# Scores and turning products of the attention in pairs: two row tiles of scores in one slot, two turning products in the next

### What does this kernel compute?

```python
attn = jnp.einsum('bhnd,bhmd->bhnm', q, k)
attn = jnp.einsum('bhnm,hg->bgnm', attn, w_l) + b_l[None, :, None, None]
attn = jax.nn.softmax(attn, axis=-1)
attn = jnp.einsum('bhnm,hg->bgnm', attn, w_w) + b_w[None, :, None, None]
out = jnp.einsum('bhnm,bhmd->bnhd', attn, v).reshape(Bq, Nq, Cq)
return out @ w_proj + b_proj
```

### What does the change do?

TensorE's slots are counted over all sequences as k = 27 b + r. In an even slot it does the scores of tiles k and k + 1 and no turning product; in an odd slot it does the turning products of tiles k - 4 and k - 3 and no scores. The other work of the slots stays where it was, and so do the orders of all other engines. The number of products is the same.

```diff
                 for r in range(RT):
                     if r in between:
                         between[r]()
-                    if this:
-                        scores(b, r, odd)
-                    for bb, q in lagging(b, r, LAG_T, prev, this):
-                        mix_turn(bb, q)
+
+                    k = b * RT + r
+                    for i in (k, k + 1) if k % 2 == 0 else ():
+                        if i < B * RT:
+                            scores(i // RT, i % RT, i // RT % 2)
+                    for i in (k - LAG_T - 1, k - LAG_T) if k % 2 else ():
+                        if 0 <= i < B * RT:
+                            mix_turn(i // RT, i % RT)
                     for bb, p, s in value_steps(b, r, prev, this):
                         av(bb, p, s, bb % 2)
```

### Where does the old version spend its time?

One profiled execution on the slowest core, in us unless ns is written; L12 is line 12 of the kernel. 1 busy time (PEld: TensorE's weight loads), 2 busy tenths in 40 slices (PEclk: granted clock), 3 DMA queues, 4 the chain that ended last, 5 costly groups with the idle time before them and its releaser, 6 DMA issues.

```text
span 2888.7 us, 70385 instructions
## 1 busy us (share of the span) xinstructions
PE 2498.8 (87%) x21633; PEld 2271.9 (79%) x21634; DVE 1493.1 (52%) x5132; ACT 1677.9 (58%) x4940; POOL 1611.5 (56%) x1788
## 2 busy tenths in 40 slices
PE   0121799999999999999999999983999999999998
PEld 0011799898998889989898988982888888888887
DVE  6873656566565655656566565645333333333332
ACT  0121778778787777877778787764333333333333
POOL 1377456666666666666666666642444444444444
PEclk9999999999999999999999999995999999999999
DMA  3221000000010000000000000016222222222222
GB/s 104 82 66 47 9 17 21 17 23 17 17 23 14 23 17 18 23 15 22 17 22 19 17 21 17 21 42 225 38 36 38 35 36 37 36 37 35 38 35 31
DMA packets 124243, 101.69 MB, mean 35 GB/s; under 512 B 48387, under 2 KB 113136, under 8 KB 123872
## 3 DMA queue, kind: packets, MB, share of 16 engines
q0 software_dynamic: 42032, 41.71, 8.8%
q1 hardware_dynamic: 81968, 56.83, 7.0%
HBM read 59.15 MB, written 39.05 MB: 34 GB/s over the span
## 4 chain that ended last, share of the span: by engine, by line
PE 71%; ACT 11%; issue 6%; POOL 4%; SPq 3%; DVE 2%; DMA 2%; ACTq 0%; POOLq 0%; DVEq 0%
PE bank L1118 17%; PE bank L992 13%; PE bank L981 13%; PE bank L1134 9%; PE bank L1006 5%; ACT prob L810 4%; PE bank L959 3%; PE bank L1016 3%; PE bank L1127 3%; SPq L438 3%; POOL xs L579 3%; ACT wz L816 2%; ACT pT L824 2%; PE bank L968 1%; ACT qh L805 1%
## 5 line engine op out<-in xcount | busy, mean ns | idle before, releaser
L981 PE MATMUL bank<-kT,qh 128*120 128x262 f32 x4320 | 733.7, 300 | 15.2 <-DVE qh L1263 7.7
L992 PE MATMUL bank<-wz,prob 121*88 121x120 f32 x5184 | 678.7, 266 | 36.3 <-ACT wz L816 28.7
L992 PEld LDWEIGHTS bank<-wz,prob 121*88 121x88 f32 x5184 | 584.7, 156 | 69.2 <-ACT wz L816 69.2
L1287 DVE TENSOR_REDUCE nmax<-bank 120x1 f32<-120x262 f32 x864 | 367.9, 426 | 458.9 <-PE bank L981 447.5
L981 PEld LDWEIGHTS bank<-kT,qh 128*120 128x120 f32 x4320 | 570.3, 184 | 41.9 <-issue 41.7
L824 ACT ACTIVATE pT<-bank 88x360 f32<-88x360 f32 (+1 forms) x864 | 402.2, 466 | 304.5 <-PE bank L992 302.3
L618 POOL TENSOR_TENSOR q_full<-qs,late 128x840 f32<-128x840 f32 (+1 forms) x256 | 403.2, 1596 | 190.0 <-DVE qh L1263 161.2
L1118 PE MATMUL bank<-wgu,x_hi 128*128 x1242 | 464.6, 428 | 1.5 <-DVE x_lo L1483 1.4
L899 ACT ACTIVATE sg<-bank 128x256 f32<-128x256 f32 x414 | 159.2, 384 | 522.0 <-PE bank L1118 522.0
L810 ACT ACTIVATE prob<-bank,nmax 120x262 f32<-120x262 f32 x864 | 406.2, 470 | 6.0 <-DVE nmax L1287 5.8
L719 POOL DMA_INDIRECT out<-yo,to_row x138 | 220.9, 1601 | 334.0 <-DVE yo L1496 308.9
(11 more groups left out here) (180 smaller groups left out, 3478.5 us busy)
## 6 DMA issues: line engine op xcount, KB each, us to landing
xe<-x SPq DMA_DIRECT2D x32, 281.2 KB
wgu<-WgT SPq DMA_DIRECT2D x8, 768.0 KB, 12.8
wgu<-WuT SPq DMA_DIRECT2D x8, 768.0 KB, 14.1
wd<-WdT SPq DMA_DIRECT2D x1, 4608.0 KB, 28.7
x_in<-xs SPq DMA_DIRECT2D x32, 133.4 KB
x_res<-xs SPq DMA_DIRECT2D x32, 132.0 KB
out<-hres SPq DMA_DIRECT2D x32, 132.0 KB
n_rows<-n SPq DMA_DIRECT2D x32, 132.0 KB
```

Of the source, the lines that this page charges most:

```text
L981: ins = pe.matmul(score_bank(r)[0:ROWS, 0:KEEP], qh[:, q, ROWS * r:ROWS * r + ROWS], kT[:, (4 * odd + k) * KEEP:(4 * odd + k + 1) * KEEP], ...
L992: ins = pe.matmul(turned_bank(b, r)[0:TILE, H * n * t:H * n * (t + 1)].rearrange("p (h q) -> p h q", h=H), prob[0:ROWS + 1, (b * RT + r) % ...
L1287: dve.tensor_reduce(nmax[0:ROWS, r:r + 1], score_bank(r)[0:ROWS, 0:KEEP], AX.X, ALU.max, negate=True).then_inc(max_done, 1)
```

### How fast was the old version?

| | before |
|---|---|
| median of 3 runs | 2889.11 us (2888.63 to 2890.48) |
| the profiled execution | 2890.45 us, span 2888.7 us |
| TensorE matmul busy | 2498.8 us (87%) |
| ScalarE busy | 1677.9 us (58%) |
| VectorE busy | 1493.1 us (52%) |
| GpSimd busy | 1611.5 us (56%) |
| mean granted TensorE clock | 0.986 |

### Faster or slower?

Slower: a run takes 2.2% more time than it did.

| | before | after |
|---|---|---|
| median | 2889.8 us (2888.63 to 2894.28, 4 runs) | 2953.95 us (2949.32 to 2956.7, 4 runs) |
| ratio to before | | 1.0217 (95% interval 1.02 to 1.0235) |
| span of the profiled execution | 2888.7 us | 2950.7 us |
| one sequence in the attention | 51.17 us | 53.18 us |
| mean granted TensorE clock | 0.986 | 0.986 |

The row for one sequence gives the mean distance from the first scores of one sequence to those of the next, over sequences 3 to 30. It went up by 2.01 us, and 32 times that is 64 us: the whole change lies in the attention.

The account below looks back on a forecast made before the run. TensorE was taken to set the attention's pace, 1.22 us a bare slot, with ScalarE close behind. 1.2 + 1.6 - 0.8 = 2.0 us a sequence, 64 us over 32 sequences, taken as 50: 2939 us, range 2868 to 2990 us.

Parts of the forecast that it names:

- 1.2 us a sequence in bare pairs of slots: Attention, slots with only scores and turning products: TensorE waits 0.2 to 0.3 us a pair, about 1.2 us a sequence.
- 1.6 in pairs at ScalarE's copies of scaled queries: Attention, four or five pairs with query copies: TensorE waits near 0.4 us each, 1.6 us a sequence.
- 0.8 saved by fewer alternations: TensorE in the attention: half the changes between scores and turning products save 0.03 us a tile, 0.8 us a sequence.
- The 14 us that were then taken off: Whole kernel: of the 64 us summed, part replaces waits that exist already, so 50 us were taken.
- the turning product k - 2: TensorE's turning product of tile k - 2: it needs ScalarE's scaling k - 2, 2.6 us later, with 2.44 us of work until then.
- The chain as written down: ScalarE after copy k - 5: exponential k - 2, scaling k - 3, copy k - 4, exponential k - 1, scaling k - 2; 2.6 us.
- let slots with projections hide the wait: Attention slots with value products or projections: TensorE's other work there hides the wait, so no loss was counted.

### Why the prediction's time and direction were right, and its reason in part wrong

The forecast was slower by 1.7%, at 2939 us; 2953.95 us was measured, slower by 2.2% and inside the range given. The sum behind it, 1.2 us a sequence in bare pairs of slots (nothing but scores and turning products on TensorE), 1.6 in pairs at ScalarE's copies of scaled queries (query copies) and 0.8 saved by fewer alternations, 64 us in all, is even the size measured. Its terms are not, and that they added up to it is luck. The 14 us that were then taken off, for waits that existed already, had no count behind them.

**The main cause.** In a pair that starts in slot k, the second scores, those of tile k + 1, wait for the exponential of tile k - 2 to empty their bank. ScalarE takes that exponential behind the copy of tile k - 5, and in pairs this copy can begin only when TensorE has just made the first of two turning products. So the release of the bank comes late once a pair. In the trace of the kernel after, 210 of 378 second scores of sequences 3 to 30 begin the load of their stationary operand (weight load) within 0.13 us of the end of the accumulator read that closes that exponential; before the change none of 756 scores came nearer than 0.80 us. The distance to the first weight load of scores rose by 1.46 of the 2.01 us that a sequence lost. With only ScalarE's exponential put ahead of the copy, it returned to its old value, and the kernel went from 2953.95 to 2906.36 us, while the distance to the first weight load of turning products hardly moved (5.75 to 5.64 us).

**Right: who holds TensorE up.** The prediction said that in pairs TensorE's queue gets ahead of ScalarE, since a copy, an exponential, a scaling and the same again stand between one turning product and the end of the pair. The trace has that chain: from the start of the second turning product of one pair to the end of the scaling for the second of the next, 2.5 us passed where 2.6 were forecast, and that pair, which holds nothing but scores and turning products, took 2.63 us instead of 2.46.

**Wrong: what waits.** The prediction named the turning product k - 2, which waits for its scaling. It does wait, and about 0.07 of the 0.17 us that such a pair lost are its: with the turning products one slot later, which removes that wait, the pair took 2.56 us. But turning products had waited for their scaling before the change too, above all in slots with query copies, and over a sequence the distance to their first loads did not grow (5.79 us before, 5.75 after). The prediction's 1.2 + 1.6 us a sequence for new waits of turning products were therefore waits that mostly existed already or moved. With the value products and the projections one slot later, the pairs took 2974.06 us; with the turning products a slot later as well, their wait for the scaling was gone and the time was still 2972.8 us. The chain as written down did pass through the exponential of tile k - 2, and the step that failed was to ask only who needs the end of the chain and not who needs its middle: the bank of the scores.

**Wrong: where the loss lies.** The prediction put 0.2 to 0.3 us on each bare pair, 1.2 us a sequence, though its own numbers, a chain of 2.6 us against 2.44 us of work on TensorE, give 0.16. The 0.16 was right where a wait came (0.17 us), but of the six places where two slots had taken 2.46 us three lost nothing, and bare pairs cost 0.26 us a sequence. Five places in or just behind slots with query copies lost 0.31 to 0.61 us each, 1.05 us a sequence where 1.6 was put; pairs that start in slots 15 and 16, by query copies too, lost nothing. And the prediction let slots with projections hide the wait. They did not: the pairs with the projection and with the values of the next sequence lost 0.43 us each, which makes 0.43 us a sequence, as each place comes up in every second sequence.

**Wrong: the gain from fewer alternations.** The prediction allowed 0.03 us a tile, 0.8 us a sequence, although the rows that it read showed no cheaper product in a longer row. A pair without a wait took 2.46 us one by one and 2.45 us in twos. With ScalarE's exponential ahead of its copy in both, pairs stood at 1.0046 of the kernel before (1.003 to 1.0063) and singles at 1.0029 (1.0019 to 1.004). By 0.01 us a pair, the term is an estimated 4 us for the kernel, not 26. It cancelled against waits that were counted too high, and that is why the sum met the result. The Trainium skill's page "TensorE: Matmul & The Clock Gate", section "Back-to-back issue gap", gives an isolated matmul of N columns a gap of N / 2.4 + 2.5 ns when the clock is full, and says that in a stream with weight loads this is too low at small N and too high at large N. For 262 columns that makes an estimate of 112 ns. This trace is near it: the weight loads within scores start 119 ns apart. Those within turning products start 104 ns apart, and five of the first with six of the second make 1.22 us, a whole bare slot, which leaves nothing for an alternation to cost.

**Smaller parts.** The projection and the values of the next sequence now stand behind another kind of step in half of the sequences, and the distance to their first loads went up by 0.47 us a sequence; within turning products 0.27 us were saved. With the exponential first these 0.47 us went away as well (0.22 against 0.20 before). That kernel was still 13 us over the one before in the same rounds (2893.04 us). By the slots in which pairs start, nearly all of it lies at four places, 0, 4, 13 and 15, with 0.15 to 0.34 us each. The order alone, in the kernel without pairs, cost 8 us, and lost it in slot 16, whose turning product needs a scaling that now stands behind an exponential waiting 0.34 us for its row maximum. Which waits make up the rest was not separated.

**How to see such a wait.** The view of waits showed 18.6 us for the scores' wait for an exponential after the change, of which one wait of 7.3 us at the start was there before, that is 11 us that are new; by the starts of the weight loads it is 1.46 us in each of 32 sequences, 47 us. The Trainium skill's page "Perfetto Trace Analysis", section "Tensor Engine Instruction (MATMUL, LD_WEIGHTS)", says that a record starts when the instruction begins to read, behind its semaphore wait, and that its end is estimated. In this trace scores have records of about 285 ns at a pace of about 0.12 us, so that a wait of 0.1 us between two of them leaves no gap at all.

### What carries over to other kernels?

When one engine's steps are grouped, write down for every step on the chain that now closes later who else is released by it, buffers included: a ring of banks that was never waited for (0.80 us of slack) became what the loop waited for when its release stood behind a step of the other engine that itself waits for the group. Put the instruction that frees a shared buffer ahead of the one that waits for new work, and check that order also without the grouping, where it cost 0.3% here. A sum that meets the measured time doesn't prove its terms; take the wait that the sum rests on away and see whether the time goes.

### What did the runs show of the hardware that I had not expected?

- Products of five score-shaped and three turning products, in single or double alternation, ran at nearly the same pace: 2.46 us for two tiles one by one and 2.45 us in twos, with no cost of changing between the two kinds that these traces can show.
- A wait that was taken away came back almost whole elsewhere in the loop. With the turning products a slot later (side work a slot later in both kernels) the distance to their first loads fell by 1.94 us a sequence, the distances to scores, to the projections to queries and keys, and to the later transposes and the router grew by 1.78 together, and the kernel fell by 1.3 us in all, within the interval.
- The clock fell in one variant. The mean granted clock was 0.986 in the profiled executions before and after (0.983 to 0.988 over the runs after), 0.982 to 0.987 over the runs with the side work a slot later, and 0.971 to 0.974 over the runs of the slowest kernel, the pairs with the turning products a slot later, in which value products waited 37.6 us. I did not test what lowered it.
